# A sixteen-batch attention stage: batches written out, score buffers numbered over all batches, projections in halves, and a table of places for TensorE and VectorE jobs

**Profiler page.** How to read it: one execution, slowest core, us unless ns; L and a number is a source line. 1 busy time by engine, 2 the same in 40 slices (tenths; PEclk the granted TensorE clock), 3 DMA queues, 4 the chain that set the end, 5 groups by cost and what they waited for, 6 DMA issues and landing times. The chain is left out here.

```text
span 1283.0 us, 27027 instructions
## 1 busy us (share of the span) xinstructions
PE 1147.3 (89%) x7265; PEld 506.5 (39%) x7304; DVE 950.3 (74%) x2935; ACT 906.2 (71%) x1372; POOL 649.8 (51%) x1102
## 2 busy tenths in 40 slices
PE   4979999999999999987999658999979999999994
PEld 1222222222222222222566457677724343444432
DVE  5767777777877777776688986466566888888774
ACT  3878999999999989996656591455535666666654
POOL 4435565655555666533555430234143665666534
PEclk9989999999999999998999979899989999999998
DMA  5674556666666555531960011000000000000001
GB/s 148 141 131 89 102 108 112 107 110 109 106 119 116 112 107 100 106 54 49 233 197 12 1 67 66 1 0 0 0 1 2 9 17 8 16 8 17 11 16 34
DMA packets 71698, 87.94 MB, mean 69 GB/s; under 512 B 10368, under 2 KB 65190, under 8 KB 66022
## 3 DMA queue, kind: packets, MB, share of 16 engines
q1 hardware_dynamic: 69326, 85.81, 32.4%
q10 hardware_dynamic: 2296, 1.25, 0.4%
HBM read 63.83 MB, written 31.59 MB: 74 GB/s over the span
## 5 line engine op out<-in xcount | busy, mean ns | idle before, releaser
L618 ACT ACTIVATE a_probs<-a_S 128x1024 f32<-128x1024 f32 x512 | 490.5, 1035 | 61.2 <-DVE a_S L795 60.6
L795 DVE TENSOR_TENSOR a_S<-a_S,a_tables 128x256 f32<-128x256 f32 (+1 forms) x512 | 279.3, 561 | 126.8 <-PE a_S L647 119.7
L654 PE MATMUL a_O<-a_probs,a_V 128*32 128x512 f32 x2048 | 276.0, 611 | 0.5 <-ACT a_probs L618 0.2
L647 PE MATMUL a_S<-a_Qs,a_Ks 48*128 48x512 bf16 x1024 | 186.4, 389 | 41.8 <-ACT a_probs L618 31.5
L647 PEld LDWEIGHTS a_S<-a_Qs,a_Ks 48*128 48x128 bf16 x1024 | 43.8, 93 | 281.5 <-ACT a_probs L618 235.6
L2365 ACT ACTIVATE e_hid<-e_H 128x512 f32<-128x512 f32 x128 | 69.4, 594 | 48.8 <-PE e_H L2473 48.8
L2054 ACT ACTIVATE g_hid<-g_H,w_b 128x512 f32<-128x512 f32 x64 | 43.9, 687 | 57.3 <-PE g_H L2086 57.3
L499 POOL CAST w_first_parts<-a_whole 128x512 bf16<-128x512 f32 x15 | 9.2, 610 | 138.1 <-DVE a_whole L805 138.1
L2471 PE MATMUL e_H<-e_gated,w_We 64*128 64x512 f32 x256 | 73.2, 648 | 1.2 <-ACT e_hid L2365 1.2
L654 PEld LDWEIGHTS a_O<-a_probs,a_V 128*32 128x32 f32 x2048 | 40.5, 108 | 75.5 <-issue 67.6
L2482 PE MATMUL e_O<-e_hid,w_We 128*64 128x512 f32 x256 | 68.7, 609 | 0.4 <-ACT e_hid L2365 0.4
(11 more groups left out here) (433 smaller groups left out, 2409.3 us busy)
## 6 DMA issues: line engine op xcount, KB each, us to landing
a_parts_dram<-a_parts SPq DMA_DIRECT2D x62, 192.0 KB, 5.9
a_Qs<-a_parts_dram SPq DMA_DIRECT2D x60, 192.0 KB
m_taps_by_step<-h_taps SPq DMA_DIRECT2D x8, 1024.0 KB, 13.3
m_taps<-m_taps_by_step SPq DMA_DIRECT2D x8, 1024.0 KB, 5.0
a_Qs<-a_parts_dram SPq DMA_DIRECT2D x60, 128.0 KB
a_parts_dram<-w_first_parts SPq DMA_DIRECT2D x32, 192.0 KB, 2.8
a_Ks<-a_parts_dram SPq DMA_DIRECT2D x30, 192.0 KB
a_Qs<-a_parts_dram SPq DMA_DIRECT2D x68, 64.0 KB
```

The source lines that it names most:

```text
L618: act.activation(probs[n % KEPT][:], S[n % RING][:], ACT.Exp).then_inc(exped, 1)
L647: mm = pe.matmul(S[n % RING][:, par, :], Ks[p][rows, pr, kb * P:(kb + 1) * P], Qs[p][Q_OF(kb)][rows, pr, :], start=True, stop=True)
L654: mm = pe.matmul(O[VC * j:VC * (j + 1), :], V[q][:, kb, HG * g + j, :], probs[(2 * m + j // 2) % KEPT][:, j % 2, :], start=(m % FILL == 0) ...
L795: v.tensor_tensor(s[:, :, where], s[:, :, where], wide, ALU.mult).then_inc(corrected, 1)
```

**Old kernel.**

| | before |
|---|---|
| time, median of 3 runs | 1286.48 us (1283.85 to 1287.04) |
| profiled execution: its time / span | 1284.83 us / 1283.0 us |
| busy share of the span: TensorE, VectorE, ScalarE, GpSimd | 89%, 74%, 71%, 51% |
| 280 to 320 us, within attention: TensorE, VectorE, ScalarE, GpSimd busy | 36.56, 31.04, 36.76, 26.04 us of 40 |
| granted TensorE clock in that stretch | 1.00 |
| exponentials of attention (L618) | 512, 490.5 us busy |

**Computes.**

```python
x = L0_attn_x                      # (16, 512, 128), float32
...
q = x @ Wq
k = x @ Wk
v = x @ Wv
latent_kv = (k + v) @ W_down_kv
k_rec = latent_kv @ W_up_k
v_rec = latent_kv @ W_up_v
...
scores = jnp.einsum('bhqd,bhkd->bhqk', qh, kh) * scale
...
decay = jnp.exp(-LAMBDA_DECAY * TIME_STEP * jnp.abs(idx[:, None] - idx[None, :]))
scores = scores * decay[None, None, :, :]
...
attn = jax.nn.softmax(scores, axis=-1)
out = jnp.einsum('bhqk,bhkd->bhqd', attn, vh)
out = out.transpose(0, 2, 1, 3).reshape(B, S, D_MODEL)
return (out @ Wo, latent_kv)
...
x = x + _layernorm(_L0_attn_ref(_layernorm(x, axis=-1), ...), axis=-1)
x = x + _layernorm(_L0_ffn_ref(_layernorm(x, axis=-1), ...), axis=-1)
```

**Patch.** The batch loop becomes a Python loop, so all 16 batches are written out. A score buffer is chosen by the place counted over all batches instead of the place within its batch, and the wait for the buffer follows. A table (TURNS, and its forms for the first, second and last batches) gives each job in M the places of its TensorE and VectorE parts; a place of 32 or more lies in the next batch. The products q, k, v and rows are issued in two halves at two places: q and k in 256 columns at a time, v and rows two of their four tiles at a time. On VectorE the two query scalings, the two halves of a normalisation, the statistics and the small steps of a norm each get a place of their own.

```diff
+    def half_stats(self, v, u, src, half):
+
+        for c in range(half * self.core.NT // 2, (half + 1) * self.core.NT // 2):
+            op = v.bn_stats(self.st[:, u, c], src[:, c])
+        if half == 1:
+            op.then_inc(self.steps, 1)
+
+    def small_step(self, v, u, step, mean=None, p=None, to=None):
+
+        k = self.slot(u, p)
+        st, diff, spread, square = self.st[:, u], self.diff[:, k], self.spread[:, k], self.square[:, k]
+        v.wait_ge(self.steps, u * self.MEASURE + (self.start + step + 1))
+        if step == 0:
+            v.tensor_tensor(diff, st[..., 1], st[..., 4], ALU.subtract)
+            v.scalar_tensor_tensor(spread, st[..., 2], D * 1e-5, st[..., 5], ALU.add, ALU.add).then_inc(self.steps, 1)
+        if step == 1:
+            if mean is None:
+                v.scalar_tensor_tensor(self.neg[:, k], diff, -0.5, st[..., 4], ALU.mult, ALU.subtract)
+            else:
+                v.scalar_tensor_tensor(mean[:, u if to is None else to], diff, 0.5, st[..., 4], ALU.mult, ALU.add)
+            v.tensor_tensor(square, diff, diff, ALU.mult).then_inc(self.steps, 1)
+        if step == 2:
+            v.scalar_tensor_tensor(self.var4[:, k], spread, 4.0 / D, square, ALU.mult, ALU.add).then_inc(self.steps, 1)
...
-        ORDER = ("v", "OT1", "headsT", "rows", "xT", "OT0", "q", "k")
-        ORDER_FIRST = ("v", "xT", "OT0", "q", "k")
-        AFTER_FIRST = len(FIRST) + len(ORDER_FIRST)
-
-        def use(t, name, first=False):
-            if first:
-                return len(FIRST) + ORDER_FIRST.index(name) + 1
-            return t * len(ORDER) + (AFTER_FIRST - len(ORDER) + ORDER.index(name) + 1)
-
-        def numbered(names, after):
-            return {name: after + k + 1 for k, name in enumerate(names)}, after + len(names)
-
-        LINEAR = use(B - 3, "k")
-        NO_MORE_X, LINEAR = numbered(("v", "OT1", "headsT", "rows", "OT0"), LINEAR)
-        LAST_BATCH, LINEAR = numbered(("OT1", "headsT", "rows", "OT0"), LINEAR)
-        END, LINEAR = numbered(("OT1", "headsT", "rows"), LINEAR)
-
-        def turn_of(t, name, first, ahead, more):
-            return use(t, name, first) if ahead else (NO_MORE_X if more else LAST_BATCH)[name]
-
-        def batches(eng, body):
-
-            body(0, 0, first=True)
-            body(1, 1)
-            with eng.Fori(0, (B - 6) // 2) as i:
-                for p in range(2):
-                    body(i * 2 + (p + 2), p)
-            for t in (B - 4, B - 3):
-                body(t, t % 2, fresh=False)
-            body(B - 2, 0, ahead=False)
-            body(B - 1, 1, ahead=False, more=False)
+        LAST_TURNS = dict(OT1=((6,), (7, 8, 8)), headsT=((9,), (10,)), rows=((11, 12), (13,)), OT0=((21,), (22, 23, 23)))
+        TURNS = dict(v=((3, 5), (6,)), xT=((7,), (8,)), q=((11, 13), (14, 15)), OT1=((16,), (17, 18, 19)),
+                     k=((20, 21), (22,)), headsT=((23,), (24,)), rows=((27, 29), (30,)), OT0=((31,), (32, 33, 34)))
+        FIRST_TURNS = dict(v=((3, 5), (6,)), xT=((18,), (19,)), q=((20, 22), (23, 24)), k=((26, 28), (30,)),
+                           OT0=((31,), (32, 33, 34)))
+        SECOND_TURNS = dict(v=((3, 5), (6,)), OT1=((8,), (9, 10, 11)), headsT=((12,), (14,)), xT=((15,), (16,)),
+                            q=((18, 20), (22, 23)), rows=((24, 25), (26,)), k=((27, 29), (30,)),
+                            OT0=((31,), (32, 33, 34)))
+
+        def turns(t):
+            if t < 2:
+                return (FIRST_TURNS, SECOND_TURNS)[t]
+            if t == B - 1:
+                return LAST_TURNS
+            return {name: at for name, at in TURNS.items() if t < B - 2 or name not in ("xT", "q", "k")}
+
+        USE, PE_STEPS, DVE_STEPS = {}, [{} for _ in range(B)], {}
+        for t in range(B):
+            for name, (pe_at, dve_at) in turns(t).items():
+                USE[t, name] = len(FIRST) + len(USE) + 1
+                for k, n in enumerate(pe_at):
+                    PE_STEPS[t].setdefault(n, []).append((name, k))
+                for k, n in enumerate(dve_at):
+                    DVE_STEPS.setdefault((t + n // TILES, n % TILES), []).append((t, name, k))
+        END = {name: len(FIRST) + len(USE) + k + 1 for k, name in enumerate(("OT1", "headsT", "rows"))}
+
+        def batches(body):
+
+            for t in range(B):
+                body(t, t % 2, first=(t == 0), ahead=(t < B - 2), more=(t < B - 1), fresh=(t < B - 4))
+
+        def slot(t, n):
+            return S[(t * TILES + n) % RING]
...
-            def rows(lhsT, w):
-                for c in range(NT):
+            def rows(lhsT, w, some=range(NT)):
+                for c in some:
                     mm = pe.matmul(M[:, tile_of(core, c)], lhsT[:, tile_of(core, c)], w[:], start=True, stop=True)
                 return mm
+
+            def begin_M(n, emit):
+                pe.wait_ge(m_free, n)
+                emit()
+
+            def end_M(emit):
+                emit().then_inc(m_full, 1)
+
+            LEFT, RIGHT = range(NT // 2), range(NT // 2, NT)
...
-            def columns(w):
+            def columns(w, some=range(NT)):
+                at = slice(some[0] * P, (some[-1] + 1) * P)
                 for j in range(D // VC):
-                    mm = pe.matmul(M[VC * j:VC * (j + 1), :], w[:, VC * j:VC * (j + 1)], xnT[:], start=True, stop=True,
-                                   skip_group_check=True)
+                    mm = pe.matmul(M[VC * j:VC * (j + 1), at], w[:, VC * j:VC * (j + 1)], xnT[:, at],
+                                   start=True, stop=True, skip_group_check=True)
                 return mm
...
-                    if n >= RING:
+                    if n >= RING or not first:
                         pe.wait_ge(exped, t * TILES + (n - RING + 1))
-                    elif not first and n < 2:
-                        pe.wait_ge(exped, t * TILES + (n - 1))
                     score(t, n, p)
                     if n % 2 == 0:
                         m = (n - 4) // 2
@@ -737,26 +771,35 @@
                             weighted(m, p)
                         elif not first:
                             weighted(SUMS + m, 1 - p)
-                    if n == 3 and more:
-                        use_M(at("v"), lambda: rows(xnT, core.Wvr))
-                    if n == 6 and not first:
-                        out_T(t * HALVES - 1, at("OT1"))
-                    if n == 9 and not first:
-                        use_M(at("headsT"), lambda: tiles_T(heads_out))
-                    if n == 11 and isinstance(t, int) and t == 1:
-                        pe.wait_ge(const, 32)
-                    if n == 11 and not first:
-                        use_M(at("rows"), lambda: rows(heads_outT, core.Wo))
-                    if n == 18 and ahead:
-                        x_T(t + 2, at("xT"))
-                    if n == 21:
-                        out_T(t * HALVES, at("OT0"))
-                    if n == 24 and ahead:
-                        project(core.Wq, at("q"))
-                    if n == 28 and ahead:
-                        project(core.Wkr, at("k"))
-
-            batches(pe, body)
+                    for step in PE_STEPS[t].get(n, ()):
+                        if step == ("v", 0):
+                            begin_M(at("v"), lambda: rows(xnT, core.Wvr, LEFT))
+                        if step == ("v", 1):
+                            end_M(lambda: rows(xnT, core.Wvr, RIGHT))
+                        if step == ("OT1", 0):
+                            out_T(t * HALVES - 1, at("OT1"))
+                        if step == ("headsT", 0):
+                            use_M(at("headsT"), lambda: tiles_T(heads_out))
+                        if step == ("rows", 0):
+                            if t == 1:
+                                pe.wait_ge(const, 32)
+                            begin_M(at("rows"), lambda: rows(heads_outT, core.Wo, LEFT))
+                        if step == ("rows", 1):
+                            end_M(lambda: rows(heads_outT, core.Wo, RIGHT))
+                        if step == ("xT", 0):
+                            x_T(t + 2, at("xT"))
+                        if step == ("q", 0):
+                            begin_M(at("q"), lambda: columns(core.Wq, LEFT))
+                        if step == ("q", 1):
+                            end_M(lambda: columns(core.Wq, RIGHT))
+                        if step == ("k", 0):
+                            begin_M(at("k"), lambda: columns(core.Wkr, LEFT))
+                        if step == ("k", 1):
+                            end_M(lambda: columns(core.Wkr, RIGHT))
+                        if step == ("OT0", 0):
+                            out_T(t * HALVES, at("OT0"))
...
+            def scale_query(n, u, w, first=False):
+                if w == QDN:
+                    scale(n, u, QDN, falling, first).then_inc(falling_done, 1)
+                else:
+                    scale(n, u, QUP, rising, first).then_inc(m_free, 1)
+
```

(138 more changed lines are left out.)

**Effect.** Change in run time: -0.94%.

The changed kernel takes 1273.97 us (median of 6, 1271.31 to 1277.31) against 1286.76 us before (median of 6, 1281.69 to 1288.10): a ratio of 0.9906 with a 95% interval of 0.9886 to 0.9926, so it is faster by 12.8 us. The profiled execution took 1271.31 us, with a span of 1269.5 us against 1283.0.

A forecast was written before the change was run, and what follows sets the result against it. TensorE was taken as the floor, 33.2 us per attention batch, 33.4 with a little waiting left, against 34.55 before; 15 x 1.15 saves 17 us from 1286.5, giving about 1269 us, range 1254 to 1286.

The forecast's parts named there:

- ScalarE's gaps as the thing to win: Attention stage: ScalarE waits 3.1 us per batch for VectorE; most of its gaps should shrink, making batches 1.15 us shorter.
- Which piece is the largest: Largest waiting piece in a batch: two consecutive query scalings on VectorE, 0.68 us each, with gaps of 0.56 and 0.77 us.
- TensorE as the floor at about 33.2 us: Attention batch: 34.55 - 1.8, about 32.8 us, plus 0.2 us each for halving query and key products, gives 33.2 us.
- The rival, narrow matmuls that take as long as wide ones: q and k products cost 2.1 us more per batch, time about 1291 us; chance of slower 0.16.
- The number of batches and the end: Whole attention stage: sixteen batches less about one for the ends, 15 x 1.15, save 17 us.

**Why the time fell, and by less than forecast.**

The main cause is shown: about half of the gain comes from numbering the score buffers over all batches, which ends a stop of TensorE at the seam of two batches. A steady batch of attention went from 34.54 to 33.50 us, and of this 1.04 us the numbering of the three score buffers over all batches won 0.53, the new places 0.26 and the products in halves 0.22, each added to the one ahead; writing the loop out won 0.03. With only the loop written out, 34.51 us per batch and a time at 1.0017 of before; with the numbering added at the old places, 33.98 us and 0.9948; with the whole change but the four products undivided, 33.72 us and 0.9947; with all of it, 33.50 us and 0.9906. Whole times do not divide as the batches do: the new places without the halves moved the batch and not the whole.

- **ScalarE's gaps as the thing to win: right.** The prediction took 34.55 us as the batch and said that most of ScalarE's gaps, 3.1 us of waiting for VectorE, should shrink. This waiting fell to about 1.2 us per batch (14.8 us in 400), and the batch became 1.04 us shorter where 1.15 was forecast.
- **Which piece is the largest: wrong.** The prediction put the two query scalings in a row first, took ScalarE's gaps of 0.56 and 0.77 us as theirs, and gave the numbering no price of its own, though it named the wait of a batch's first score. Only the gap of 0.77 us stands behind the scalings. The exponential that follows the 0.56 us starts at 312.39 us; what VectorE ran ahead of its score's multiplication (311.92 us) were the statistics and small steps of a norm, and the scalings came after:

```profile
310.04 0.86 DVE L168 BATCH_NORM_STATS2 xst<-XY  x4
...
311.82 0.16 DVE L182 SCALAR_TENSOR_TENSOR next_var<-next_spread,next_square 128x4 f32<-128x4 f32 x1
311.92 0.43 DVE L795 TENSOR_TENSOR a_S<-a_S,a_tables 128x256 f32<-128x256 f32 x1
312.26 1.28 DVE L805 TENSOR_TENSOR a_whole<-a_M,a_tables 128x512 f32<-128x512 f32 x2
```

The numbering won more than all the new places. Counted within a batch, 32 places over three buffers give place 30 of one batch and place 0 of the next the same buffer. So the first score waited for the last but one exponential, and TensorE stood still for 1.1 us. TensorE of the kernel before, at places 31 and 0:

```profile
282.94 0.39 PE L647 MATMUL a_S<-a_Qs,a_Ks 48*128 48x512 bf16 x2
284.44 0.39 PE L647 MATMUL a_S<-a_Qs,a_Ks 48*128 48x512 bf16 x2 [1.11 <-ACT a_probs L618]
```

Numbered over all, the first score takes the buffer of place 29, free one exponential earlier, and waits 0.22 us with the jobs at their old places. The waits of the trace before showed the stop only as the longest of TensorE's waits for ScalarE, 1.2 us; that was the row to follow.

- **TensorE as the floor at about 33.2 us: wrong.** The sum took the batch less TensorE's waits for ScalarE, 34.55 - 1.8 us, plus 0.4 us for halving two products. Halving made all four longer, the query product from 1.04 to 1.28 us and the values from 1.16 to 1.42: with whole products TensorE was busy for 32.16 us a batch, with halves for 33.06. Still the halves shorten the batch by 0.22 us, and taking 0.7 us of matmuls out of each batch shortens it by 0.18 only. That the batch came to 33.50 us, near the forecast 33.4, is luck: the floor it was added up from is not what holds it.
- **What holds the changed batch instead: shown in part.** One chain without slack runs from GpSimd through VectorE. At place 21 two small VectorE instructions with both inputs in SBUF last until the GpSimd instruction under way ends, and GpSimd's chain from place 11 to there takes 11.0 us. When a moved norm step made that chain start 0.33 us later, the batch grew by 0.34 us, all of it in ScalarE's gap behind place 21, though TensorE's work was the same and VectorE's stalls at places 26 to 28 had become 1.2 us shorter. That the batch follows a later chain is shown; what an earlier or shorter one would win was not tried. In the changed kernel ScalarE's gap there is only 0.15 us. ScalarE works for 31.72 of the 33.50 us, and no gap of it in the batch read is longer than 0.23 us.
- **Spreading VectorE's jobs is needed, not optional, under the new places.** With the jobs of VectorE bunched again, the batch takes 35.58 us at full granted clock, slower than the kernel before, and mostly 37.1 us, with a mean granted clock of 0.95. About 0.9 us of that is one small VectorE instruction that lasts 1.13 us, as long as GpSimd's subtraction; in the one batch where it came ahead of the subtraction it took 0.15 us and the batch 34.71.
- **The rival, narrow matmuls that take as long as wide ones: it did not come.** A query product went from 1.04 to 1.28 us, not to 2.1.
- **The number of batches and the end: mis-sized.** The forecast took 15 batches at 1.15 us, 17 us. Eleven steady batches gave 11.6 us, and attention ended 15.2 us earlier in all. Then the next stage gave about 2 us back: TensorE's idle time ahead of its first matmul grew from 3.75 to 5.91 us. It is 5.83 us with the loop written out and nothing else, so it comes with the writing out; the instruction queues move 1.26 MB in the changed kernel instead of 0.88. VectorE, which releases that matmul, is idle ahead of its own first instruction there for 4.30 instead of 1.89 us, with no wait that the profile shows. What makes it so isn't shown. The medians moved by 12.8 us.

**What to carry to other kernels.**

When a ring of buffers is indexed by the place within a loop body, check that the length of the body is a multiple of the ring; if it is not, the seam runs with fewer buffers. Numbering through, a few lines, was half of the gain of a batch here. An engine that shows 99% busy is not thereby the limit: take some of its work away and see whether the time follows. Before a small job is moved to a place that looks free, look at what it triggers on another engine and when that engine's chain comes back to the one it came from.

**What the runs showed of the hardware.**

Small VectorE instructions can stand still for a whole GpSimd instruction. In the changed kernel `next_diff` (four elements on each partition, both inputs in SBUF) took 0.70 us where it otherwise takes 0.15, and ended with GpSimd's subtraction, which took its usual 1.16 us:

```profile
306.88 0.70 DVE L197 TENSOR_TENSOR next_diff<-xst 128x4 f32<-128x4 f32 x1
```

```profile
306.41 1.16 POOL L528 TENSOR_TENSOR a_whole<-a_whole,a_parts 128x512 f32<-128x512 f32 x1 [0.18 <-POOL a_parts L525]
```

The score correction, with one input in PSUM and one in SBUF, took its usual 0.41 us at 303.09 us, in the middle of another such subtraction. The Trainium skill, page "SBUF — State Buffer", section "Who interferes with whom", says that a VectorE instruction with two SBUF inputs contends with a GpSimd instruction that reads SBUF, that one with at most one SBUF input outside the two-port modes does not, and that whoever issues first blocks the other; these rows agree. The other order is seen once, in a batch of the kernel with VectorE's jobs bunched: there small VectorE instructions ran at their usual length from 469.02 to 469.45 us, and GpSimd's subtraction started 0.47 us behind the cast ahead of it instead of 0.18.

TensorE's granted clock had a mean of 0.95 in most steady batches of the kernel with VectorE's jobs bunched, so a part of each ran at the lower of its two levels, 1.2 instead of 2.4 GHz. These batches left TensorE idle for 2.6 of 37.13 us, where the changed kernel leaves 0.4 of 33.50, and were 1.5 us longer than one with as much idle time at 1.00 (35.58 us). Why that one kept its clock isn't shown.
